# A four-layer sequence kernel: the first layer's expert product in 26 full and 8 half-and-half blocks instead of 38 full ones

## The chip, the cores and the metric

The kernel runs on one core of a Trainium2 chip. The metric is the device time of one execution in microseconds (us), as the median of the runs; less is better. The profile shows one execution. Its engines: PE is TensorE (PEld its weight loads), DVE is VectorE, ACT is ScalarE, POOL is GpSimd, and SP is SyncE, which here only issues DMAs.

## The reference

The input `x` has 128 sequences of 32 tokens with 128 features. Four layers follow one another:

```
L0: rotate neighbouring features of each sequence by its angles theta, phi
L1: e = itok_B_0_7[b] (8 experts);  h = gelu(x @ Wi[e] + bi[e])        # 128 -> 512
    y = layernorm(h @ Wo[e] + bo[e] + x) * gamma[e] + beta[e]          # 512 -> 128
L2: hid = gelu(y @ down_W.T + down_b)                                  # 128 -> 32
    eo = hid @ expert_W[domain].T + b[domain] + emb[domain]            # 16 domains, 32 -> 32
    x2 = layernorm(eo @ up_W.T + up_b + y) * gamma + beta              # 32 -> 128
L3: U_o, V_o = gram_schmidt(U), gram_schmidt(V)   # 32 columns each
    strength = sigmoid gates of the mean over tokens and of a safety score
    out = x2 + strength * ((x2 @ basis) @ basis.T[:, :R] @ resp_w.T + biases)
```

Everything is float32. The expert of each sequence is data, so the kernel sorts the sequences on the chip.

## The kernel before

**Sorting into blocks.** A block holds 4 sequences of one expert, 128 tokens, the height of a full tile. The 128 sequences are sorted by expert, and each expert's group is padded to a multiple of 4. In the worst case this takes W = (128 + 8 x 3) // 4 = 38 blocks, and the kernel always runs 38. The front computes counts, ranks and slots with small VectorE operations and small matmuls; `ohw` says which expert a block has, `ew_i` is the table from which SyncE reads the expert for each weight load, `cw_i` the place of each block in sorted order. At the end of the front six matmuls (loop over `c`, line 843) pick the bias, gamma and beta columns of each block into `vecW`.

**First layer.** `gather(k)` on GpSimd fetches four blocks of `x` by an indirect DMA; `turn_a` (ScalarE) and `turn_b` (VectorE) rotate them, `x_turn` (TensorE) transposes them, and `x_T` (ScalarE) copies them to `xT`. Then a loop over blocks `w` runs on all engines with its own offset on each:

- TensorE, in iteration `w`: `to_hidden(w)` (4 products of 128 columns into `half(w, c)`), `turn(w - 4)` (transpose of `y1`), `x_turn` in every fourth iteration, `to_tokens(w - 1)` (transpose of the residual, bias, 4 products with `Wo`). A float32 product is two instructions.
- ScalarE: `to_order(w - 4)` writes the normalised block to `x1T` in sorted order, then four Gelus of 128 columns.
- VectorE, in step `w`: `bn_stats` and `bn_aggr` of block `w - 2`, `y1` of block `w - 3`, one `turn_b`, and in the steps 0 to 31 one step of Gram-Schmidt on `U` and `V` together. That step is `stream_shuffle` of `Z` into `Zp`, a power on GpSimd (line 276), add, reciprocal, multiply, and the update of `Z` (line 669).
- GpSimd: the power of step `w`, the power of `rstd` of block `w - 2`, and a `gather` in every fourth iteration.
- SyncE: the loads of `Wi` and `Wo` of each block (256 KB each, 4 buffers), each as soon as the block that used the buffer is done. In between come a DRAM write and four reads for `dW`, the domain matrices of the second layer.

Each engine executes its queue in order; the order is written out by hand, and semaphores tie the engines together. With `POST` = 33, the work behind Gram-Schmidt is put into VectorE's steps by number: step 33 makes `Zs`, step 34 splits the domain bias `brow` into three bf16 parts (`split3(1)`), step 35 does the same for the response bias. SyncE writes the three parts of `brow` to DRAM and reads them back in another layout as `brow3`.

**Tail.** The second and third layers run over 8 groups of 16 sequences in a software pipeline over `t` from -2: `up(t)`, `expert(t + 1)`, `down(t + 2)`, `post` (the matmuls that make the 128 x 128 matrix `M` from the Gram-Schmidt result), `turn` of the last blocks, `residual`, `gate`, `back`, `response`. `expert(0)` waits for `brow3`:

```
            def expert(i):
                if i == 0:
                    pe.wait_ge(s["dW_done"], 16 * H)
                    pe.wait_ge(s["brow3_done"], 16)
```

`down`, `expert` and `up` address TensorE in tiles of 32 columns (`expert` and `up` of 32 rows as well), four or more of which can be at work at a time.

Of the kernel before, what the change touches and what calls it, by code (L numbers as in the profile page):

```python
# [5 lines left out]
def cond_seq_program(nc, x, expert1_col, expert1_row, expert2_col, angles, l1_w,  # L6
# [5 lines left out]
    B, S, D = x.shape  # L12
# [5 lines left out]
    Q = 4  # L18
    W = (B + E1 * (Q - 1)) // Q
    NSLOT = W * Q  # L20
    WP = -(-W // 4) * 4
# [4 lines left out]
    NWI = 4  # L26
# [8 lines left out]
    NSB = NB * WB * Q  # L35
    KA = 2
# [8 lines left out]
    for name, n in (("before", B), ("expert", E1), ("before8", E3), ("part3", 1), ("part", 1), ("octet", 1), ("row", 1),  # L45
                    ("windows", WP), ("slots", NSB), ("ident", NP), ("below", A), ("eye32", A), ("third", 3),
                    ("in_group", H), ("win_at", WP), ("in_block", NB), ("in_last", NB), ("unfold", NP)):
        c_at[name] = (c_n, c_n + n)
        c_n += n

    ctx = ExitStack()
    with ctx:
# [15 lines left out]
        def param(name):  # L68
# [10 lines left out]
        xT = sb("xT", [D, NB * WB, NP])  # L79
# [4 lines left out]
        oh16 = sb("oh16", [NP, WP], bf16)  # L84
# [12 lines left out]
        ohw = sb("ohw", [E3, 2, WP])  # L97
        rank = sb("rank", [B, 8])
        at = sb("at", [B, 3])
        place, place_t = sb("place", [B, NSB]), sb("place_t", [B, KA * WB * Q, SO])  # L100
        order, order_t = sb("order", [B, B]), sb("order_t", [B, H, B // H])
        ew_i, cw_i = sb("ew_i", [1, WP], i32), sb("cw_i", [1, WP], i32)
# [4 lines left out]
        vecW = sb("vecW", [D, IC + 2, W])  # L107
# [45 lines left out]
            cnt_done wcount_a wcount_done start_mm start_done base_done end_done ohw_a ohw_done rank_mm rank_done  # L153
            at_mm at_done place_done order_done gi_mm gi_done tr_mm tr_done slot_mm of_slot_done row_done by_id_done of_pos_done pos_mm rot_a rot_done xT_mm xT_done ew_mm ew_done vec_mm vec_done
            ang_a ang_b ang_c ang_d ang_e trig_done nst_done
            mm1_done gelu_done mm2_done oh16_done bo24_done bst_done mv_done ve_done rstd_done y1_done
            y1T_done x1T_done
            half_done junk_done gram_mm z_done piv_done gpow_done t0_done gadd_done grec_done t_done
# [5 lines left out]
            tanh_done st_done o_done rrow_a rsp_a rsp_b rsp_c rsp_d rsp_done out_done  # L164
# [26 lines left out]

        def window_regs(eng, name, table, top):
# [16 lines left out]
        def _(sp):  # L209
# [6 lines left out]
            for w in range(W):  # L216
                sp_load(w)
                e = sp_expert(w)

                if w == 2:  # L220
                    sp.wait_ge(s["xT_done"], 1)
                after(sp, "mm1_done", 2 * (w - NWI + 1))
                ld(sp, wi[:, w % NWI, :], l1_w[:, 0, bass.ds(e, 1), :].rearrange("p o n -> p (o n)"), f"ld_wi{w % NWI}")
                after(sp, "mm2_done", w - NWI + 1)
                ld(sp, wo[:, w % NWI, :], l1_w[:, 1, bass.ds(e, 1), :].rearrange("p o n -> p (o n)"), f"ld_wo{w % NWI}")
                if w == 9:
# [3 lines left out]
                if w == 13:  # L230
                    sp.wait_ge(s["dwd_done"], 16)
                if w in (13, 17, 21, 25):
                    h = (w - 13) // 4
# [961 lines left out]
```

## Time and profile before

| | |
|---|---|
| median of 3 runs | 154.24 us (153.79 to 154.37) |
| profiled execution, its own time | 153.78 us |
| its span in the profile | 152.0 us |
| PE, DVE, ACT, POOL busy | 94%, 73%, 66%, 63% of the span |
| mean DMA rate over the span | 184 GB/s, 28.0 MB |
| share of PE in the chain that ended last | 81% |

The span is the time from the first to the last instruction; 1.8 us of the execution lie around it. A busy share is an average over stages: the front (to 17.5 us), the block loop (to 106.2 us) and the tail (to 152.0 us) have different limits, so each stage has to be read by itself.

### The profile page before, as it was taken

How to read it: one execution, taken by the hardware profiler on the slowest of the kernel's cores; microseconds unless marked ns; L12 is line 12 of the kernel's file. 1: busy time of each engine (PE TensorE's matmuls, PEld its weight loads, DVE VectorE, ACT ScalarE, POOL GpSimd, SP SyncE). 2: the span in 40 equal slices, each digit the busy share in tenths (PEclk: the TensorE clock that was granted, in tenths of full speed). 3: DMA queues.
4: the chain of work that ended last, by engine and by line, in shares of the span. 5: the costliest groups of instructions: out<-in, count | busy, mean ns of one | idle time of the engine just before them, and what ended most of it. 6: DMA issues, size and time to landing. Idle time of an engine off the chain costs nothing.

```text
span 152.0 us, 5074 instructions
## 1 busy us (share of the span) xinstructions
PE 142.6 (94%) x1633; PEld 130.7 (86%) x1633; DVE 111.0 (73%) x534; ACT 100.4 (66%) x309; POOL 96.3 (63%) x199
## 2 busy tenths in 40 slices
PE   6889999999999999999999999999998999999940
PEld 3479999999999999998999999999776778898930
DVE  0778278787878888787987989874245877788970
ACT  3034296686786968869687787866648886668720
POOL 4262155977778878878778777433236667778752
PEclk9965559999999999999999999999999999999995
DMA  4649386799989899798988767830000000212133
GB/s 74 261 122 330 130 285 209 263 310 307 363 277 274 277 271 305 236 275 284 259 293 266 267 210 236 286 111 4 0 4 4 4 4 2 75 71 73 69 138 138
DMA packets 18157, 28.00 MB, mean 184 GB/s; under 512 B 6426, under 2 KB 6867, under 8 KB 18131
## 3 DMA queue, kind: packets, MB, share of 16 engines
q1 hardware_dynamic: 16076, 21.90, 44.8%
q0 software_dynamic: 1584, 5.24, 11.2%
q10 hardware_dynamic: 470, 0.53, 1.1%
q8 instruction: 13, 0.21, 0.6%
q14 instruction: 14, 0.11, 0.2%
HBM read 25.02 MB, written 2.65 MB: 182 GB/s over the span
## 4 chain that ended last, share of the span: by engine, by line
PE 81%; DVE 5%; DMA 4%; issue 3%; POOL 2%; ACT 2%; POOLq 1%; SPq 1%; DVEq 0%; ACTq 0%
PE bank L870 22%; PE bank L884 22%; PE bank L1019 4%; DMA wi<-in_l_w 4%; PE bank L858 3%; PE bank L1064 3%; PE bank L892 3%; PE bank L879 3%; PE bank L801 2%; PE bank L1010 2%; PE bank L1029 2%; PE bank L843 2%; ACT y L462 2%; PE bank L881 1%; POOL out L324 1%
## 5 line engine op out<-in xcount | busy, mean ns | idle before, releaser
L417 ACT ACTIVATE hT<-bank,vecW 128x128 f32<-128x128 f32 x152 | 43.4, 374 | 3.6 <-PE bank L870 3.5
L870 PE MATMUL bank<-xT,wi 128*128 128x128 f32 x304 | 42.5, 285 | 0.2 <-DMA wi<-in_l_w 0.2
L884 PE MATMUL bank<-wo,hT 128*128 128x128 f32 x304 | 42.5, 283 | 0.0
L870 PEld LDWEIGHTS bank<-xT,wi 128*128 128x128 f32 x304 | 38.6, 199 | 0.5 <-DMA wi<-in_l_w 0.4
L884 PEld LDWEIGHTS bank<-wo,hT 128*128 128x128 f32 x304 | 37.4, 194 | 0.5
L276 POOL TENSOR_TENSOR gsv<-Zp,phalf 64x1 f32<-64x1 f32 x32 | 22.8, 713 | 18.5 <-DVE Zp L642 18.3
L404 ACT ACTIVATE x1T<-bank,vecW 128x128 f32 x38 | 17.5, 461 | 18.4 <-PE bank L892 18.3
L288 POOL TENSOR_TENSOR rstd<-ve,mhalf 128x1 f32<-128x1 f32 x38 | 21.0, 552 | 3.2
L608 DVE SCALAR_TENSOR_TENSOR xr<-xg,tr,xr 128x128 f32<-128x128 f32 x40 | 16.6, 426 | 0.8 <-ACT xr L365 0.8
L657 DVE TENSOR_SCALAR y<-bank,mv,rstd 128x128 f32<-128x128 f32 x38 | 15.1, 397 | 0.6 <-POOL rstd L288 0.6
L311 POOL TENSOR_TENSOR ln2s<-ln2s,mhalf 128x4 f32<-128x4 f32 x8 | 8.2, 1024 | 10.5 <-DVE ln2s L750 10.5
L264 POOL DMA_INDIRECT xg<-in_x,gi x10 | 10.3, 1029 | 7.0 <-DVE gi L565 3.5
L738 DVE BATCH_NORM_STATS2 bst<-bank 128x6 f32<-128x128 f32 x32 | 7.1, 285 | 9.6 <-PE bank L1019 9.6
L638 DVE BATCH_NORM_STATS2 bst<-bank 128x6 f32<-128x128 f32 x38 | 10.8, 285 | 3.2 <-PE bank L884 3.1
L462 ACT ACTIVATE y<-bank,ln2s 128x128 f32<-128x128 f32 x32 | 12.0, 460 | 1.0 <-POOL ln2s L314 1.0
L285 POOL TENSOR_SCALAR ve<-mv 128x1 f32<-128x1 f32 x38 | 7.3, 192 | 7.2 <-DVE mv L645 7.2
L661 DVE TENSOR_SCALAR gsv<-gsv 64x1 f32<-64x1 f32 x32 | 4.6, 145 | 9.2 <-POOL gsv L276 6.2
L892 PE MATMUL bank<-cst,y 128*128 128x128 f32 x38 | 10.8, 285 | 0.1
L879 PE MATMUL bank<-cst,xT 128*128 128x128 f32 x38 | 10.5, 277 | 0.0
L324 POOL DMA_INDIRECT out<-x2k,row_i x8 | 8.2, 1026 | 3.3 <-DVE x2k L731 2.0
L669 DVE SCALAR_TENSOR_TENSOR Z<-Zp,gsv,Z 64x64 f32<-64x64 f32 x32 | 8.9, 277 | 1.1
L666 DVE TENSOR_SCALAR gsv<-gsv 64x1 f32<-64x1 f32 x32 | 8.5, 265 | 1.2
(214 smaller groups left out, 268.5 us busy)
## 6 DMA issues: line engine op xcount, KB each, us to landing
wi<-in_l_w SPq DMA_DIRECT2D x38, 256.0 KB, 3.9
wo<-in_l_w SPq DMA_DIRECT2D x38, 256.0 KB, 3.4
prm<-in_params SPq DMA_DIRECT2D x1, 852.5 KB, 6.1
dw_by_batch<-dG SPq DMA_DIRECT2D x1, 512.0 KB, 5.2
dW<-dw_by_batch SPq DMA_DIRECT2D x4, 128.0 KB, 4.5
cst<-in_const_f ACTq DMA_DIRECT2D x1, 193.5 KB, 6.1
cst<-in_const_f ACTq DMA_DIRECT2D x1, 182.0 KB, 2.6
xg<-in_x,gi POOLq DMA_INDIRECT x10, 4.4
```

The costliest lines, as they stand in the source:

```text
L276: pool.tensor_tensor(gsv[:, 0:1], Zp[:, w:w + 1], phalf[0:2 * A, :], ALU.pow)\
L288: pool.tensor_tensor(rstd[:, p:p + 1], ve[:, p:p + 1], mhalf[:, 0:1], ALU.pow)\
L404: act.activation(x1T[:, :, bass.ds(at_w, Q * SO)], T1[:, 0:NP].rearrange("p (g k) -> p g k", g=G), ACT.Identity, scale=vecW[:, IC, w:w + 1 ...
L417: act.activation(hT[:, w % 2, c * NP:(c + 1) * NP], half(w, c), ACT.Gelu, bias=vecW[:, c, w:w + 1]).then_inc(s["gelu_done"], 1)
L462: last = act.activation(y2[:, p, g * D:(g + 1) * D], UP[p][:, g * D:(g + 1) * D], ACT.Identity, scale=ln2s[:, r, 1, g:g + 1], bias=ln2s[:, ...
L608: dve.scalar_tensor_tensor(parts4(xr, k % 2)[:, :, o], parts4(xg, k)[:, :, i_], tr[:, k, c:c + 1], parts4(xr, k % 2)[:, :, o], ALU.mult, A ...
L638: dve.bn_stats(bst[:, v % 2, :], OT[v % 3][:, 0:NP]).then_inc(s["bst_done"], 1)
L657: dve.tensor_scalar(y1[:, u % NY, :], OT[u % 3][:, 0:NP], mv[:, u % 2, 0:1], rstd[:, u % 2:u % 2 + 1], ALU.subtract, ALU.mult).then_inc(s[ ...
L870: last = mm(half(w, c), wi[:, w % NWI, c * D:(c + 1) * D], xT[:, w, :], start=True, stop=True)
L879: mm(OT[w % 3][:, 0:NP], xT[:, w, :], ident, is_transpose=True, start=True, stop=False)
L884: last = mm(OT[w % 3][:, 0:NP], hT[:, w % 2, c * NP:(c + 1) * NP], wo[:, w % NWI, c * D:(c + 1) * D], start=False, stop=(c == IC - 1))
L892: pe.transpose(T1[:, 0:NP], y1[:, w % NY, :], ident).then_inc(s["y1T_done"], 1)
```

## The change

Each expert's group is cut into full blocks of 4 sequences without padding, and what is left over is padded to a multiple of 2 and cut into half blocks of 2 sequences. Two half blocks, of the same or of different experts, make one block of 128 tokens. In the worst case there are NF = 26 full blocks of one expert and NH = 16 half blocks, so W is 34, and there are 42 weight loads instead of 38. If there are more full groups than 26, the rest go as half blocks too.

- In the last 8 blocks both products run in tiles of 32 columns of the array: `to_hidden` as 32 products of 64 columns, `to_tokens` as 16 of 128 and a bias product for each quarter. ScalarE runs 8 Gelus of 64 columns and two half `to_order` for each.
- The weight buffers are 8 instead of 4, with a rule `behind` by which the loads may run ahead: 4 blocks at first, up to 8 from load 26 on.
- The front is reordered: the index of the first gather is computed before that of the second; the slots of the first 24 blocks before the rest; the tables of the half blocks come in a second part, for which some 30 small VectorE operations are added. `keep_warm` runs once, not twice; the `keep_busy` groups are gone but for one, now with 512-column bf16 operands, behind `x_turn(0)`.
- `by_order`, the Gram matrix and the last slots move on TensorE from ahead of block 0 to behind `to_hidden(0)`; `rows_out` behind `to_tokens(0)`. VectorE has `slots_of(1)` ahead of its loop.
- In the tail, `residual(0)` is issued in iteration -2 instead of -1, and each `post` one iteration later, behind `turn`.
- `POST` and the steps that hang on it are as before. Several semaphores are merged into counting ones (`ang_step`, `gs_step`, `rsp_step`).

```diff
+    NF = (B - E1 * (Q - 1)) // Q
+    NH = (B - NF * Q + E1) // 2
+    NH += NH % 2
+    W = NF + NH // 2
+    LW = NF + NH
+    LP = -(-LW // 4) * 4
+    REST = NF * Q
...
+    NWI = 8
...
+        def load_of(w, h=0):
+
+            return w if w < NF else NF + 2 * (w - NF) + h
+
+        def window_of(l):
+
+            return l if l < NF else NF + (l - NF) // 2
+
+        def gelus(i):
+
+            return (IC // 2) * (i + 1) if i < 2 * NF else IC * NF + IC * (i - 2 * NF + 1)
...
+                behind = 4 + max(0, min(NWI - 4, (l - 10) // 4))
+                w = max(window_of(max(0, l - NWI)), window_of(l) - behind)
+                free = (l >= NWI or l >= behind) and w >= 0
+                if free:
+                    sp.wait_ge(s["mm1_done"], 2 * (w + 1))
+                ld(sp, wi[:, l % NWI, :], l1_w[:, 0, bass.ds(e, 1), :].rearrange("p o n -> p (o n)"), f"ld_wi{l % NWI}")
+                if free:
+                    sp.wait_ge(s["mm2_done"], w + 1)
+                ld(sp, wo[:, l % NWI, :], l1_w[:, 1, bass.ds(e, 1), :].rearrange("p o n -> p (o n)"), f"ld_wo{l % NWI}")
...
+            f, hh = slice(0, NF), slice(NF, LP)
+            dve.tensor_scalar(ohw[:, 0, f], const("windows", E3)[:, f], cnt[:, 2:3], None, ALU.is_ge)
+            step(dve.tensor_scalar, rest[:, 0:1], cnt[:, 2:3], -1.0, float(NF), ALU.mult, ALU.add)
...
+            slots_of(0)
             dve.wait_ge(s["ew_mm"], 1)
-            dve.tensor_copy(ew_i[:, :], bk[5][0:1, 0:WP]).then_inc(s["ew_done"], 1)
...
 
                 for _ in range(n):
-                    mm(bk[0][:, 0:NP], zeros[:, 0:NP], zeros[:, 0:NP], start=True, stop=True)
+                    mm(bk[0][:, :], brow3[:, 0, :], brow3[:, 0:4, :].rearrange("p i n -> p (i n)"), start=True, stop=True)
 
             pe.wait_ge(s["zeros_done"], 1)
-            keep_warm(2)
+            keep_warm(1)
...
-            keep_busy(2)
-
-            pe.wait_ge(s["place_done"], 1)
...
+            mm(bk[5][0:1, 0:NF], const("part", E1), ohw[0:E1, 0, 0:NF], start=True, stop=True).then_inc(s["ew_mm"], 1)
+            pe.wait_ge(s["rest_step"], 7)
+            mm(bk[4][0:E3, 504:505], const("before8", E1), rest[0:E1, 4:5], start=True, stop=True).then_inc(s["rest_mm"], 1)
+            pe.wait_ge(s["of_slot_done"], 1)
...
+            pe.wait_ge(s["rest_step"], 16)
+            pe.wait_ge(s["at_done"], 1)
+            mm(bk[6][:, 2:7], oh1r[0:E1, :], alt[0:E1, :], start=True, stop=True).then_inc(s["alt_mm"], 1)
+            pe.wait_ge(s["ohw_done"], 2)
...
+            mm(bk[5][0:1, 128:128 + LP - NF], const("part", E1), ohw[0:E1, 0, NF:LP], start=True, stop=True)
+            mm(bk[5][0:1, 192:192 + NH], rest[0:E1, 12:13], ohw[0:E1, 0, NF:LW], start=True, stop=True)\
+                .then_inc(s["ew_mm"], 1)
...
             for c in range(IC + 2):
                 rows_c = bi_s[:, c * D:(c + 1) * D] if c < IC else (g_s, be_s)[c - IC]
-                last = mm(bk[4][:, c * W:(c + 1) * W], rows_c, ohw[0:E1, 0, 0:W], start=True, stop=True)
+                if c == 0:
+                    pe.wait_ge(s["ohw_done"], 2)
+                last = mm(bk[4][:, c * LP:(c + 1) * LP], rows_c, ohw[0:E1, 0, :], start=True, stop=True)
             last.then_inc(s["vec_mm"], 1)
...
-            keep_busy(2)
+
+            def gram():
+
+                pe.wait_ge(s["gi_done"], 1)
+                for m in range(2):
+                    last = mm(bk[6][A * m:A * m + A, 0:A], uv_s[:, m * A:(m + 1) * A], uv_s[:, m * A:(m + 1) * A],
...
+                last.then_inc(s["gram_mm"], 1)
...
+                    if w < NF:
+                        last = mm(half(w, c), wi[:, w % NWI, c * D:(c + 1) * D], tokens(w), start=True, stop=True)
+                    else:
+                        for h in range(2):
+                            for j in range(4):
+                                a = c * D + A * j
+                                last = mm(half(w, c)[A * j:A * j + A, h * NP // 2:(h + 1) * NP // 2],
+                                          wi[:, load_of(w, h) % NWI, a:a + A], xT[:, 2 * w + h, :], start=True, stop=True)
...
+                else:
+                    for j in range(4):
+                        l = load_of(w, j // 2)
+                        mm(o[A * j:A * j + A, 0:NP], oh16[:, l:l + 1].broadcast_to([NP, A]), bo24[:, 2, :], start=False,
+                           stop=False, skip_group_check=True)
+                    for c in range(IC):
+                        pe.wait_ge(s["gelu_done"], gelus(2 * w - 1) + 2 * (c + 1))
+                        for j in range(4):
+                            l, a = load_of(w, j // 2), c * NP + A * j
+                            last = mm(o[A * j:A * j + A, 0:NP], hT[:, w % 2, a:a + A], wo[:, l % NWI, c * D:(c + 1) * D],
+                                      start=False, stop=(c == IC - 1), skip_group_check=True)
...
             x_turn(0)
-            by_order()
+            keep_busy(2)
             pe.wait_ge(s["tr_done"], 1)
-            pe.wait_ge(s["gi_done"], 2)
+            pe.wait_ge(s["gi_done"], KA + 1)
             for w in range(W + 1):
                 if w < W:
                     to_hidden(w)
...
                 if w == 0:
-                    rows_out()
+                    by_order()
+                    gram()
+                    pe.wait_ge(s["place_done"], KA + 2)
+                    mm(bk[3][0:NSB - NSF, 0:7], place[:, NSF:NSB], ang[:, 6:13], start=True, stop=True).then_inc(s["slot_mm"], 1)
+                if w == 1:
+                    pe.wait_ge(s["of_slot_done"], 2)
+                    mm(bk[3][:, 64:64 + 7 * (NB - KF)], const("unfold", NSB - NSF),
...
+                        .then_inc(s["tr_mm"], 1)
...
+                if w == 1:
+                    rows_out()
...
-                if t <= 2:
-                    post(t + 3)
                 if t < 1:
                     turn(W - 1 + t)
+                if t == -2:
+                    residual(0)
+                if -1 <= t <= 3:
+                    post(t + 2)
...
-                if 0 <= t + 1 < NQ:
+                if 1 <= t + 1 < NQ:
                     residual(t + 1)
```

## Rows read from the trace of the kernel before

**Rows 1.** Timeline, one step of VectorE's loop (start us, us, engine, line, operation).

```profile
75.18 0.28 DVE L638 BATCH_NORM_STATS2 bst<-bank 128x6 f32<-128x128 f32 x1
75.40 0.21 DVE L642 STREAM_SHUFFLE Zp<-Z 64x64 f32<-64x64 f32 x1
...
75.69 0.76 POOL L276 TENSOR_TENSOR gsv<-Zp,phalf 64x1 f32<-64x1 f32 x1 [0.48 <-DVE Zp L642]
...
77.36 0.28 DVE L638 BATCH_NORM_STATS2 bst<-bank 128x6 f32<-128x128 f32 x1
```

**Rows 2.** Timeline, GpSimd in a step with a gather.

```profile
79.75 1.03 POOL L264 DMA_INDIRECT xg<-in_x,gi  x1 [0.17 <-issue]
...
80.80 0.59 POOL L276 TENSOR_TENSOR gsv<-Zp,phalf 64x1 f32<-64x1 f32 x1
```

**Rows 3.** Timeline, the end of `y1` and the transpose that reads it.

```profile
85.26 0.40 DVE L657 TENSOR_SCALAR y<-bank,mv,rstd 128x128 f32<-128x128 f32 x1
...
85.72 0.33 PE L892 MATMUL bank<-cst,y 128*128 128x128 f32 x1
```

**Rows 4.** Timeline, the end of the front and the first steps.

```profile
11.27 2.78 PE L843 MATMUL bank<-ohw,prm 8*128 8x38 f32 x12
...
15.25 1.06 PE L858 MATMUL bank<-cst,xr 128*128 128x128 f32 x4
...
17.48 2.07 PE L870 MATMUL bank<-xT,wi 128*128 128x128 f32 x8
...
18.23 0.21 DVE L642 STREAM_SHUFFLE Zp<-Z 64x64 f32<-64x64 f32 x1
...
23.42 0.28 DVE L638 BATCH_NORM_STATS2 bst<-bank 128x6 f32<-128x128 f32 x1
```

**Rows 5.** The chain that ended last: `x_turn(7)` and the last block's product (start, us).

```profile
78.95 0.44 PE bank L858 x4
...
105.28 0.95 PE bank L884 x8
```

**Rows 6.** Timeline, products in tiles: `up`, `expert`, `down`.

```profile
109.55 1.08 PE L1019 MATMUL bank<-prm,eo 32*32 32x128 f32 x32
...
110.73 0.45 PE L998 MATMUL bank<-hid,dW 32*32 32x32 f32 x32
...
111.11 0.43 PE L979 MATMUL bank<-x1T,prm 128*32 128x128 f32 x8
```

**Rows 7.** Timeline, ScalarE: one block's `to_order` and Gelus.

```profile
99.79 0.46 ACT L404 ACTIVATE x1T<-bank,vecW 128x128 f32 x1 [0.58 <-PE bank L892]
...
100.14 1.13 ACT L417 ACTIVATE hT<-bank,vecW 128x128 f32<-128x128 f32 x4
```

**Rows 8.** Busy us by engine; the last three columns are granted clock, DMA share, GB/s.

```profile
40.00:50.00 10.00, 10.00 (x92) 9.94 (x91) 8.45 (x47) 7.96 (x27) 7.37 (x19) 1.00 0.98 295
...
80.00:90.00 10.00, 9.96 (x89) 9.66 (x88) 8.46 (x43) 7.95 (x27) 7.72 (x18) 1.00 0.82 265
```

**Rows 9.** Timeline, step 34, the round trip of `brow`, and `expert(0)`.

```profile
96.15 0.30 DVE L638 BATCH_NORM_STATS2 bst<-bank 128x6 f32<-128x128 f32 x1
...
98.01 0.21 DVE L513 CAST bparts<-brest 32x128 bf16<-32x128 f32 x1
...
99.21 0.42 SPq L174 DMA_DIRECT2D domain_bias_parts<-bparts  x1
...
101.52 0.39 SPq L174 DMA_DIRECT2D brow<-domain_bias_parts  x1
...
107.22 0.24 PE L993 MATMUL bank<-in_group,brow 128*32 128x128 bf16 x4 [0.21 <-ACT hid L453]
```

**Rows 10.** TensorE's busy us, then granted clock, DMA share, GB/s.

```profile
22.00:23.00 1.00, 1.00 (x9) 0.74 0.52 193
...
146.00:147.00 1.00, 0.03 (x1) 1.00 0.00 0
...
148.00:149.00 1.00, 0.00 (x0) 0.91 0.58 221
```

More of the change, by code:

```diff
@@ new lines, in _ @@
+            step(dve.tensor_scalar, alt[:, 2:4], alt[:, 0:2], -1.0, rest[:, 5:6], ALU.mult, ALU.add, need=14)
+            dve.wait_ge(s["ohw_a"], 2)
+            dve.tensor_tensor(ohw[:, 0, hh], ohw[:, 0, hh], ohw[:, 1, hh], ALU.mult).then_inc(s["ohw_done"], 1)
+            dve.wait_ge(s["tr_done"], 1)
+            dve.tensor_scalar(gi[:, KA:KF], bk[2][:, 7 * KA + 6:7 * KF:7], const("octet"), None, ALU.add).then_inc(s["gi_done"], 1)
+            dve.wait_ge(s["pad_zero"], 1)
+            dve.wait_ge(s["ohw_done"], 2)
@@ new lines, in _, with turn_b @@
+            dve.tensor_copy(oh16[0:E3, :], ohw[:, 0, :]).then_inc(s["oh16_done"], 1)
+            def turn_b(k, r):
+                o, i_, c = ((0, 1, 2), (1, 0, 0), (2, 3, 3), (3, 2, 1))[r]
+                dve.wait_ge(s["rot_a"], 2 * k + r // 2 + 1)
+                dve.scalar_tensor_tensor(parts4(xr, k % 2)[:, :, o], parts4(xg, k)[:, :, i_], tr[:, k, c:c + 1],
+                                         parts4(xr, k % 2)[:, :, o], ALU.mult, ALU.add).then_inc(s["rot_done"], 1)
+            for r in range(4):
+                turn_b(0, r)
@@ L859, in x_turn, with tokens @@
                 last.then_inc(s["xT_mm"], 1)
+            def tokens(w):
+                return xT[:, 2 * w:2 * w + 2, :].rearrange("p h x -> p (h x)")
             def to_hidden(w):
-                pe.wait_ge(s[f"ld_wi{w % NWI}"], 16 * (w // NWI + 1))
+                for h in range(1 if w < NF else 2):
+                    l = load_of(w, h)
+                    pe.wait_ge(s[f"ld_wi{l % NWI}"], 16 * (l // NWI + 1))
                 if w % WB == 0:
@@ L867, in to_hidden @@
                     if c % 2 == 0:
-                        after(pe, "gelu_done", 2 * (2 * w + c // 2 - 2))
-                    last = mm(half(w, c), wi[:, w % NWI, c * D:(c + 1) * D],
-                              xT[:, w, :], start=True, stop=True)
+                        before = 2 * w + c // 2 - 3
+                        if before >= 0:
+                            pe.wait_ge(s["gelu_done"], gelus(before))
+                    if w < NF:
+                        last = mm(half(w, c), wi[:, w % NWI, c * D:(c + 1) * D], tokens(w), start=True, stop=True)
+                    else:
+                        for h in range(2):
+                            for j in range(4):
+                                a = c * D + A * j
+                                last = mm(half(w, c)[A * j:A * j + A, h * NP // 2:(h + 1) * NP // 2],
+                                          wi[:, load_of(w, h) % NWI, a:a + A], xT[:, 2 * w + h, :], start=True, stop=True)
                     if c % 2 == 1:
```

373 lines of the change are left out of this document (219 added, 154 removed).

## The prediction

> **What bounds the kernel now.** I read the busy shares first (the table above): TensorE is busy for 94% of the span, VectorE for 73%. That names TensorE, but a share is an average. So I went to the timeline of a middle stretch and followed one step of VectorE's loop. Each of the first 32 steps carries one step of Gram-Schmidt: shuffle, a power on GpSimd, three small operations, the update of `Z`. It is a closed ring, for the next step can't begin before `Z` is updated: from `bn_stats` to `bn_stats` 77.36 - 75.18 = 2.18 us, of which the shuffle at 75.40 and the power at 75.69 to 76.45 are the first half [rows 1]. TensorE needs 2.23 us a block on average. When GpSimd issues a gather at the time of the shuffle (79.75), the power begins at 80.80, 1.05 us after the shuffle instead of 0.29; as it is then 0.17 us shorter itself, the step is 0.6 us longer [rows 2]. The ring is thus as long as TensorE's work, and in the second half it leads: TensorE's transpose `turn` starts at 85.72, 0.06 us after `y1` of the step is written [rows 3]. So TensorE saturates the loop, and the Gram-Schmidt ring is a second bound just behind it. A change that starts the ring later delays the loop, however much TensorE is relieved.
>
> **The front.** Before, `x_turn(0)` ran at 15.25 to 16.31, `by_order` from there to 17.48, then the first block; VectorE began its loop at 18.23 and step 2 at 23.42 [rows 4]. TensorE's products for `vecW` took 2.78 us ahead of this (11.27 to 14.05) [rows 4]. In the new order these products wait for the second half of `ohw`, some 24 more small VectorE operations at about 0.1 us; I put their start at 11.9 (half a microsecond later) and their end at 14.6. Two `keep_busy` groups ahead of `x_turn` go, so it runs at 14.6 instead of 15.25, the copy `x_T(0)` takes 0.65 after it, and the first block starts at about 16.5, 1.0 us earlier. But `by_order` and the Gram matrix now come behind that block on TensorE's queue: 16.5 + 2.07 (block at the low clock [rows 4]) + 1.17 (`by_order`, 16.31 to 17.48) + 0.3 + about 1.1 for VectorE's copies and `slots_of(1)` = 21.2 for the start of VectorE's loop, 3.0 us later than before. Some 0.6 us come back, because in step 1 VectorE waited for ScalarE's `turn_a(1)`, which is then long done. So step 2 begins 2.4 us later; if the clock rises sooner, thanks to the denser start, 0.8 less. I take **+2.0 us**, and it reaches the end of the full blocks undiminished, since the ring is the bound there [rows 3]. Bounds: -1.0 (ring never binds, the earlier first block counts) and +2.6.
>
> **26 + 8 instead of 38 blocks.** The 26 full blocks stay. From `x_turn(7)` at 78.95 to the end of the last block at 106.23 there are 27.3 us now [rows 5]. Afterwards this stretch holds one `x_turn` 0.44, the full second half of block 25 (1.1), seven rounds of half blocks of P each, another `x_turn` with its two mode changes (0.55), and the last second half (1.25): 3.3 + 7P. For TensorE, P: the second product is 32 instructions of 128 columns in 32-column tiles, as in `up`, which took 1.08 us with its latency; the first is 64 instructions of 64 columns, the same sum, about 0.95; `turn`, transpose and bias 0.25 [rows 6]. A change between full array and tiles costs about 0.10 us: `down` starts at 111.11, the 32x32 products before it ran from 110.73 to 111.18 with the last one's own latency of 0.19, so their last began at 110.99 [rows 6]. Two a round: P = 2.3. For ScalarE: four Gelus of 128 columns take 1.13; eight of 64 columns cost between 1.13 and 2.0 us (eight at today's spacing of 0.25); with no row for this width I take the middle, 1.55. Two half `to_order` instead of one of 0.46: 0.6, upper bound 0.92 [rows 7]. ScalarE is at 1.6 to 2.9, likeliest 2.2. Both engines together: P = 2.35 (2.2 to 2.9). The stretch is 19.8 us: **-7.5 us** (-8.6 to -3.7).
>
> For the tiles a page speaks against the change. In the trace 32 products of 32 columns in tiles take 0.45 us with latency [rows 6], some 8 ns each. The Trainium skill (TensorE: Matmul & The Clock Gate, on the 56 ns gap) says that start-to-start never falls below about 25 ns; by that the 64 small products would take 1.6 us, P about 3.0, and the stretch would save only 3 us. The row disagrees with this for tiles, so the sum goes by the row.
>
> **Weights.** 42 loads of 512 KB instead of 38, and 16 of them for the last 8 rounds, 1 MB each 2.35 us = 446 GB/s. The DMA engines moved 295 GB/s at a share of 0.98 (with the small packets of `dW`) and 265 at 0.82, which makes 300 to 325 when full [rows 8]. Eight buffers let the loads run up to 8 ahead, by one more each four blocks; this needs some 25% more traffic just where the share is 0.98, so part of the lead is not built. With loads up to 30 landed when block 26 begins, 11 are left, 5.8 MB, 18 us at 325 GB/s, and they are needed within 17 us. I take **+0.5 us** (0 to +3).
>
> **The tail.** `expert(0)` waits for `brow3`, which VectorE splits in step 34 (POST + 1), SyncE writes to DRAM and reads back. The step number did not change, but the blocks end at 34 now instead of 38. So the cover of four blocks is gone: step 34 begins when block 32 is finished, 1.3 us before the last block ends. From `bn_stats` (96.15) to the end of the split (98.22) it took 2.07 us; the write was issued at 99.21 and the read at 101.52, 2.3 us; the read I take to last as long [rows 9]. -1.3 + 2.1 + 2.3 + 2.3 = 5.4 us after the last block, where `expert(0)` started 1.0 us after it (107.22 against 106.23) [rows 5, 9]. Behind it on TensorE's queue are `down(1)`, `post`, `turn` and all of the tail, which starts as one chain. **+4.4 us** (+3.5 to +5.5). `residual(0)` and `post` move away from between `expert(0)` and `up(0)`, 2.33 us apart now [rows 6, 9]; what stays there takes 1.5, but the three products of `post(2)` come into the next round: **-0.5 us** (-0.9 to 0).
>
> **The clock.** TensorE then stands idle for some 4.5 us. The granted clock fell at 148.8, after the last matmul at 146.0, so 3 us without work were enough; at the front it stayed at half (1.2 GHz) until 22.5, 5 us after the first block began [rows 10]. A clock that falls in the stall and comes back 4 to 5 us after `expert(0)` doubles about 2 us of TensorE's work on the chain `expert(0)`, `up(0)`: **+2.1 us** (0 to +3).
>
> **Sum.** +2.0 - 7.5 + 0.5 + 4.4 - 0.5 + 2.1 = +1.0 us. On the profiled execution, 153.78 us (span 152.0 and 1.8 around it), that is 154.8; on the median of the runs, 154.24, it is **155.2 us**. A difference under 0.5%, 0.8 us, can't be told from none: the likeliest outcome is just on the slower side.
>
> **Rivals.**
> 1. *The clock holds, or its loss falls in waits of the other engines.* For it: in the tail TensorE waits for ScalarE anyway. Against: the drop after 3 us [rows 10]. All else as above: 155.2 - 2.1 = 153.1, faster; it decides from a clock loss under 1.3 us on. Chance 0.25.
> 2. *The `brow3` round trip is hidden or the late ring doesn't bind.* If `expert(0)` starts 1 us after the last block, stall and clock loss go: 148.7. If only the ring is harmless, 152 to 153. For it: TensorE's own work is as long as the ring, and the wait that shows it is thin, 0.06 us. Against: [rows 3, 9]. Chance 0.13.
> 3. *The half blocks are dear*: P at 2.9 through ScalarE, or the weights late by 3 us. 155.2 + 3.9 = 159.1, or 157.7. For it: the DMA share of 0.98 [rows 8]. Against: the tiled rows and the load lead. Chance 0.2.
> 4. *The floor of 25 ns per product holds in tiles.* P = 3.0, 159.8. The tiled products speak against it [rows 6]: 0.02. The page named above is what would make it so.
>
> The forecast itself (stall and lost clock, cheap half blocks) has 0.4, with its own range 153.8 to 156.8. A range of 151.0 to 158.0 leaves out half of rival 2 and the upper part of 3 and 4. Faster by over 0.5%: 0.21 of rival 1, 0.11 of rival 2, 0.02 of the forecast, 0.34. Within: 0.25, from the lower part of the forecast and the edge of rival 1. Slower: 0.41.
>
> **What the profile of the changed kernel should show.** `Zp` shuffled first near 21 instead of 18.2; `turn` waiting for `y1` in blocks 18 to 26; `x_turn(7)` near 81; half-block rounds of 2.35 us; the last block ending near 101; `bparts` written only after block 32; TensorE idle for over 4 us ahead of `expert(0)`, and the granted clock at half a few microseconds after. It would be wrong if `expert(0)` follows the last block within 2 us, if the clock row stays at full speed, or if the half-block rounds take over 2.6 us.

## The result and the profile after

The changed kernel takes 162.27 us (median of 4, 161.25 to 163.48) against 154.01 us for the kernel before on the same chip: 1.0539 times the time, 95% interval 1.045 to 1.0628. The forecast was 155.2 us with a range of 151.0 to 158.0. Executions of one kernel can differ by up to 4%, so every ratio and interval here goes by the executions within 1.5% of that kernel's shortest, while the medians are those of all of them. The profiled execution took 162.94 us and has a span of 160.9, against 152.0.

I split the span at three instructions of TensorE: the start of `x_turn(7)`, the end of the last block's second product (start plus duration of its row), and the start of `expert(0)`.

| us | before | forecast | after |
|---|---|---|---|
| start of `x_turn(7)` | 78.8 | +2.0 | 81.0 (+2.2) |
| from there to the end of the last block | 27.4 | -7.0 | 27.9 (+0.5) |
| from there to `expert(0)` | 1.0 | +4.4 | 3.7 (+2.7) |
| `expert(0)` to the end | 44.8 | +1.6 | 48.3 (+3.5) |
| span | 152.0 | +1.0 | 160.9 (+8.9) |

The front first, in the timeline of TensorE and VectorE, the counterpart of [rows 4].

```profile
11.33 2.78 PE L967 MATMUL bank<-ohw,prm 8*128 8x44 f32 x12
14.06 1.12 PE L987 MATMUL bank<-cst,xr 128*128 128x128 f32 x4
...
15.95 2.05 PE L1006 MATMUL bank<-xT,wi 128*128 128x128 f32 x8
...
20.36 0.21 DVE L757 STREAM_SHUFFLE Zp<-Z 64x64 f32<-64x64 f32 x1
...
25.51 0.28 DVE L753 BATCH_NORM_STATS2 bst<-bank 128x6 f32<-128x128 f32 x1
```

The first block starts 1.5 us earlier, the first shuffle 2.1 us later (18.23 before) and step 2 2.1 us later (23.42), and 2.2 us of that are still there at `x_turn(7)`.

Next the chain of work that ended last, from `x_turn(7)` to `expert(0)` (start, us, what), the counterpart of [rows 5].

```profile
81.17 0.44 PE bank L987 x4
...
85.20 0.78 PE bank L1011 x53
85.97 1.63 issue
87.61 0.41 PE bank L1011 x11
...
91.08 1.79 issue
92.87 0.90 PE bank L1039 x25
...
99.81 1.67 issue
...
106.28 0.93 PE bank L1039 x32
...
109.33 1.46 DMA domain_bias_parts<-bparts
...
110.80 1.73 DMA brow<-domain_bias_parts
...
112.61 0.30 PE bank L1161 x4
```

The rows marked issue are what the forecast had no word for. TensorE stops in the middle of a group of like products (53 of 64 done, then 11 more) and waits for no semaphore that the profile shows. With one of 0.21 us at 96.55 these gaps make 5.30 us. Between the first and the second lie 126 weight load and product pairs (11 + 1 + 1 + 4 + 32 + 64 + 1 + 1 + 4 + 7), and as many to the third. The chain passes from 106.28 to the split, since that waits for block 32 alone; the last block's product follows behind it, in TensorE's timeline:

```profile
87.95 0.33 PE L1047 MATMUL bank<-cst,y 128*128 128x128 f32 x1
...
88.39 1.05 PE L1039 MATMUL bank<-wo,hT 128*32 128x128 f32 x32
89.26 1.07 PE L1011 MATMUL bank<-xT,wi 128*32 128x64 f32 x64
90.26 0.33 PE L1047 MATMUL bank<-cst,y 128*128 128x128 f32 x1
...
104.65 1.09 PE L1011 MATMUL bank<-xT,wi 128*32 128x64 f32 x32 [0.44 <-ACT hT L470]
...
107.38 0.30 PE L1047 MATMUL bank<-cst,y 128*128 128x128 f32 x1 [0.23 <-ACT x1T L446]
...
107.80 1.14 PE L1039 MATMUL bank<-wo,hT 128*32 128x128 f32 x32
...
112.61 0.30 PE L1161 MATMUL bank<-in_group,brow 128*32 128x128 bf16 x4 [2.45 <-DMA brow<-domain_bias_parts]
```

A round without a gap is short: `turn` starts at 87.95 and again at 90.26, 2.31 us. ScalarE's part of such a round, the counterpart of [rows 7]:

```profile
88.68 1.73 ACT L470 ACTIVATE hT<-bank,vecW 128x64 f32<-128x64 f32 x8
90.62 0.46 ACT L434 ACTIVATE x1T<-bank,vecW 128x128 f32<-128x128 f32 x1 [0.21 <-PE bank L1047]
```

Instructions come over DMA queues of their own. One of them shows in the list of queues for the stretch from 85 to 86 us, at whose end the first gap begins (packets, MB, share of the 16 engines):

```profile
q1 hardware_dynamic: 134, 0.23, 62.4%
q8 instruction: 1, 0.02, 5.9%
```

Over the whole span this instruction queue has 17 packets and 0.28 MB instead of 13 and 0.21, 16 KB each; the changed kernel has 576 more products on TensorE (2209 against 1633), 4.6 times 126, so I take this queue for TensorE's. The packets fit the gaps one by one (us):

| packet of the instruction queue starts | 85.30 | 90.39 | 94.55 | 98.89 |
|---|---|---|---|---|
| and has landed | 86.24 | 91.32 | 95.53 | 100.23 |
| TensorE goes on behind its gap | 87.61 | 92.87 | 96.77 | 101.48 |
| later than the landing by | 1.4 | 1.6 | 1.2 | 1.3 |

The weights are no part of these gaps: of each half block the second load has landed before the first product starts, for the last block 0.6 us before (102.99 against 103.59).

Last the windows: busy us of TensorE, its weight loads, VectorE, ScalarE and GpSimd, then granted clock, DMA share, GB/s, the counterpart of [rows 8, 10].

```profile
80.00:90.00 10.00, 8.37 (x339) 7.47 (x335) 7.72 (x41) 7.50 (x31) 6.39 (x16) 1.00 0.80 268
90.00:100.00 10.00, 7.81 (x288) 6.33 (x277) 5.27 (x28) 6.86 (x30) 4.42 (x12) 1.00 0.74 233
110.00:115.00 5.00, 2.55 (x56) 1.49 (x58) 1.88 (x10) 1.75 (x6) 0.55 (x1) 0.74 0.06 13
115.00:120.00 5.00, 5.00 (x85) 3.51 (x78) 1.41 (x10) 2.69 (x11) 1.21 (x2) 0.50 0.02 5
120.00:125.00 5.00, 5.00 (x99) 3.60 (x102) 2.01 (x11) 2.48 (x10) 0.98 (x1) 0.74 0.00 0
```

TensorE was busy for 9.96 of the ten microseconds from 80 in [rows 8] and is for 8.37 now, though the DMA share is no higher. Behind the stall the clock stands at half (1.2 GHz) where it was at full.

### The profile page after: what moved, and what is told of

Read it like the earlier page. It is cut to its first block, busy times and chain, and to the rows that moved or that the text cites. A ratio compares the mean times of both kernels' runs of the same rounds, so it can differ in the third digit from the quotient of the medians.

```text
span 160.9 us, 6197 instructions
## 1 busy us (share of the span) xinstructions
PE 140.5 (87%) x2209; PEld 122.7 (76%) x2209; DVE 109.4 (68%) x546; ACT 101.0 (63%) x327; POOL 93.6 (58%) x190
## 4 chain that ended last, share of the span: by engine, by line
PE 47%; DVE 19%; POOL 17%; issue 8%; DMA 4%; ACT 1%; POOLq 1%; SPq 0%; ACTq 0%; DVEq 0%
POOL gsv L305 9%; PE bank L1187 5%; PE bank L1011 5%; PE bank L1028 4%; PE bank L1006 4%; PE bank L1039 4%; PE bank L1232 3%; PE bank L1047 3%; POOL xg L293 3%; DVE Z L784 2%; DVE gsv L781 2%; PE bank L1178 2%; DVE Zp L757 2%; DMA ang<-in_angles 2%; PE bank L1197 2%
## 5 line engine op out<-in xcount | busy, mean ns | idle before, releaser
L465 ACT ACTIVATE hT<-bank,vecW 128x128 f32<-128x128 f32 x104 | 29.8, 373 | 5.7 <-PE bank L1006 5.5
L1006 PE MATMUL bank<-xT,wi 128*128 128x128 f32 x208 | 29.8, 289 | 0.3 <-DMA wi<-in_l_w 0.3
L1028 PE MATMUL bank<-wo,hT 128*128 128x128 f32 x208 | 29.4, 285 | 0.0
L1006 PEld LDWEIGHTS bank<-xT,wi 128*128 128x128 f32 x208 | 26.9, 203 | 1.4 <-issue 0.8
L1028 PEld LDWEIGHTS bank<-wo,hT 128*128 128x128 f32 x208 | 25.9, 196 | 0.3
L434 ACT ACTIVATE x1T<-bank,vecW 128x128 f32<-128x128 f32 x26 | 11.9, 459 | 15.4 <-PE bank L1047 15.4
L470 ACT ACTIVATE hT<-bank,vecW 128x64 f32<-128x64 f32 x64 | 14.4, 336 | 0.0
L1011 PE MATMUL bank<-xT,wi 128*32 128x64 f32 x512 | 9.9, 220 | 3.9 <-issue 3.3
L1011 PEld LDWEIGHTS bank<-xT,wi 128*32 128x32 f32 x512 | 8.6, 110 | 4.8 <-issue 3.9
L1039 PE MATMUL bank<-wo,hT 128*32 128x128 f32 x256 | 9.2, 274 | 2.0 <-issue 2.0
```

Of the source, the lines that this page charges most:

```text
L465: act.activation(hT[:, w % 2, c * NP:(c + 1) * NP], half(w, c), ACT.Gelu, bias=vecW[:, c, w:w + 1]).then_inc(s["gelu_done"], 1)
L470: act.activation(hT[:, w % 2, c * NP:(c + 1) * NP][:, cols], half(w, c)[:, cols], ACT.Gelu, bias=vecW[:, c, l:l + 1]).then_inc(s["gelu_don ...
L1006: last = mm(half(w, c), wi[:, w % NWI, c * D:(c + 1) * D], tokens(w), start=True, stop=True)
L1011: last = mm(half(w, c)[A * j:A * j + A, h * NP // 2:(h + 1) * NP // 2], wi[:, load_of(w, h) % NWI, a:a + A], xT[:, 2 * w + h, :], start=Tr ...
L1028: last = mm(o[:, 0:NP], hT[:, w % 2, c * NP:(c + 1) * NP], wo[:, w % NWI, c * D:(c + 1) * D], start=False, stop=(c == IC - 1))
L1039: last = mm(o[A * j:A * j + A, 0:NP], hT[:, w % 2, a:a + A], wo[:, l % NWI, c * D:(c + 1) * D], start=False, stop=(c == IC - 1), skip_grou ...
```

## The experiments

Theory: three costs add up, the gaps in the half blocks because TensorE's instructions arrive late, the `brow3` stall with the clock that it costs, and the late ring. Rivals: late weights, ScalarE, or the tiled products themselves. The table has all runs, with the same three marks. The expectations call 107.2 us the end of the last block; it is that of block 32, as said above, and the last ends at 108.9.

| kernel | median us | times the kernel before | `x_turn(7)` | to the last block's end | to `expert(0)` | to the end |
|---|---|---|---|---|---|---|
| before | 154.0 to 155.1 | 1 | 78.8 | 27.4 | 1.0 | 44.8 |
| changed | 162.27 | 1.054 | 81.0 | 27.9 | 3.7 | 48.3 |
| 1: 64-column tiles | 157.05 | | 80.9 | 23.9 | 3.8 | 47.1 |
| 2: no late loads | 156.79 | 1.013 | 80.1 | 23.7 | 3.7 | 47.2 |
| 3: before, 32-column tiles | 161.36 | 1.042 | 78.9 | 33.0 | 0.9 | 44.7 |
| 4: early split | 159.80 | 1.029 | 80.5 | 28.6 | 3.4 | 45.6 |
| 5: as 3, no late loads | 159.18 | 1.034 | 79.7 | 31.4 | 0.9 | 44.8 |
| 6: busy in the stall | 160.02 | 1.036 | 80.2 | 27.9 | 5.4 | 44.3 |
| 7: front back | 160.70 | 1.037 | 79.2 | 28.0 | 3.7 | 48.2 |
| 8: early split and `hb2` | 156.26 | 1.006 | 80.2 | 27.9 | 1.2 | 44.3 |
| 9: as 1, hidden product whole | 161.10 | 1.033 | 82.5 | 26.3 | 3.6 | 45.6 |
| 10: all repairs, 64-column tiles | 150.81 | 0.967 | 79.3 | 22.9 | 1.1 | 44.2 |
| 11: as 10, hidden product whole | 153.73 | 0.994 | 80.0 | 26.2 | 1.1 | 44.3 |
| 12: as 11, no late loads | 154.28 | 0.997 | 79.8 | 26.2 | 1.1 | 44.3 |

**1. 64-column tiles.** Half as many products of twice the width, in both products of the half blocks.

```diff
-for j in range(4):
-    a = c * D + A * j
-    last = mm(half(w, c)[A * j:A * j + A, cols_h],
-              wi[:, load_of(w, h) % NWI, a:a + A], ...)
+for j in range(2):
+    a = c * D + 2 * A * j
+    last = mm(half(w, c)[2 * A * j:2 * A * j + 2 * A, cols_h],
+              wi[:, load_of(w, h) % NWI, a:a + 2 * A], ...)
```

> The half blocks in tiles of 64 columns instead of 32: the same columns streamed, half the instructions. Theory (TensorE's instructions come late, once per some 126 pairs of weight load and product, because their fetch waits behind the weight loads): the idle stretches of 1.6 to 1.8 us inside a group of products become rarer and shorter, since a stretch of instructions then lasts about 5 us instead of 2.8; the last block ends 4 to 6 us earlier than 107.2, and the time is 156 to 158 us. Rival 1 (ScalarE's 8 Gelus and 2 half copies set the round): ScalarE's work is unchanged, so the rounds and the time stay within 1 us of 162.3. Rival 2 (the weights come late): unchanged as well.

Measured: 157.05 us (median of 4). One execution took 153.52 us and the other three, the profiled one among them, 156.60 to 157.53, so there is no ratio with an interval. In the profile the stretch to the end of the last block is 4.0 us shorter. One gap is left on TensorE:

```profile
97.48 1.15 PE L1011 MATMUL bank<-xT,wi 128*64 128x64 f32 x32 [2.13 <-issue]
```

It stands ahead of a block's first product. That product needs two weight loads. The chain has the first landing at 96.05; the second was issued at 90.82, and the list of DMA issues gives its time to landing (size, us):

```profile
wi<-in_l_w SPq DMA_DIRECT2D x1, 256.0 KB, 6.6
```

It landed at 97.39, 0.09 us before the product. So the gaps inside the groups go with the number of instructions, and the late weights come out from behind them.

**2. No late loads.** SyncE issues no load from number 30 on and TensorE doesn't wait for them, so that part of the result is left out.

```diff
 for l in range(LW):
+    if l >= 30:
+        continue
```

> The changed kernel without its last 12 weight loads (30 to 41); the last blocks compute with the weights that happen to lie in the buffers, so the output is not the reference's. The instruction count is unchanged. Theory of the late instruction fetch: with the weight traffic gone from about 78 us on, the fetch is quick, the idle stretches of 1.6 to 1.8 us shrink to 0.2 or 0.3, as after 104 us in the changed kernel, and the last block ends 5 to 6 us earlier. Rival 1 (ScalarE or the tiles themselves set the round): rounds of 3.2 us on average stay. If the sheer number of instructions were too much for the fetch even with the DMA engines free, the stretches would stay as well.

Measured: 156.79 us, ratio 1.013 (1.0036 to 1.0224). The same instructions, the DMA engines nearly empty. The waits of TensorE put down to issue (us in total, times, longest), and the window:

```profile
PE bank L1014 <- issue: 0.8, 2, 0.5
...
PE bank L1043 <- issue: 0.6, 1, 0.6
```

```profile
90.00:100.00 10.00, 9.20 (x375) 7.85 (x366) 5.24 (x29) 7.54 (x33) 4.50 (x13) 1.00 0.02 6
```

1.4 us in three gaps where the changed kernel has 5.3. So the loads make 3.9 us of the gaps, and 1.4 stay without any load. TensorE goes on 1.2 to 1.5 us behind the landing of an instruction packet here too. What differs is when the next packet starts: 1.1 to 1.4 us after TensorE has gone on, against 1.4 to 2.8 us in the changed kernel.

**3. The kernel before in 32-column tiles.** Its last 8 blocks keep their one expert and their loads, and only the form of the products changes: 64 and 32 small ones instead of 8 and 8.

```diff
-last = mm(half(w, c), wi[:, w % NWI, c * D:(c + 1) * D], xT[:, w, :], ...)
+for h in range(2):
+    for j in range(4):
+        a = c * D + A * j
+        last = mm(half(w, c)[A * j:A * j + A, cols_h], wi[:, w % NWI, a:a + A], xT[:, w, cols_h], ...)
```

> The kernel before with one part of the change: the last 8 of its 38 full blocks run in the 32-column tiles (64 products of 64 columns and 16 of 128, as in a half block), with one expert, one weight load a block and four Gelus of 128 columns. Theory of the late fetch: the weight traffic in blocks 30 to 37 is one load a block and ends at 99 us, so only the first of these blocks meet a loaded queue; one or two idle stretches of 1 to 1.7 us, time 154.5 to 157. Rival 1 (tiles or mode changes dear in themselves): all eight rounds grow alike, by 0.5 us or more each, 158 or more. If the count of instructions costs nothing without the double loads: within 0.8 us of the kernel before.

Measured: 161.36 us, ratio 1.0419 (1.0324 to 1.0514), more than was expected. Without a second expert, a late ring or a `brow3` stall, tiles alone cost 5.6 us between the marks. The chain has 2.46 us in five gaps; the longest:

```profile
103.97 0.78 PE bank L878 x55
104.74 1.03 issue
105.77 0.33 PE bank L878 x9
```

A clean round is 2.31 us instead of 2.11, which makes 1.6 us for 8 blocks: the time is in the rival's range, but the rounds don't grow by its 0.5 us each. The remaining 1.5 us I can't place one by one.

**4. The split of the bias rows early.** In VectorE's step 28 instead of 34, and its store ahead of load 39 instead of behind the last load, 41.

```diff
-if w == POST + 1:
+if w == 28:
     dve.wait_ge(s["bias_done"], 1)
     split3(1, brow[:, :], brest, bparts)
```

> The changed kernel with the split of the domain bias in VectorE's step 28 instead of 34 and its DRAM write ahead of load 39. As predicted in the step on the tail: expert(0) starts 1 to 1.5 us after the last block instead of 5.4, TensorE has no idle stretch, the granted clock stays at full speed, and the time falls by 4.2 (stall) + 3.5 (clock) = 7.5 to 8 us, to about 154.5. Rival (other work of step 33 to 36 or the last y1 is late as well, so the stall only changes its name): less than 4 us. If the clock falls for another reason than this stall: 4.2 us less only.

Measured: 159.80 us, ratio 1.0294 (1.02 to 1.0388), 2.5 us less, well short of what the theory had. `expert(0)` starts no earlier, at 112.47. The `brow3` wait is gone, but ScalarE's `hid(0)` now ends the wait, the rival:

```profile
111.96 0.37 ACT L511 ACTIVATE hid<-bank,db4s 128x128 f32<-128x128 f32 x1 [2.53 <-DVE hb L825]
```

`hb2` sits in VectorE's step 36, behind the last `y1`; in the changed kernel it ran at 111.84, hidden by the DMA leg beside it. The gain came from TensorE's clock, which fell less far (0.82 from 115 to 120 us instead of 0.50).

**5. The same as 3 without late loads.** The loads of blocks 30 to 37 are left out, as in 2.

```diff
 for w in range(W):
+    if w >= 30:
+        continue
```

> The kernel before with its last 8 blocks in 32-column tiles, now with no weight load for blocks 30 to 37 (these blocks multiply with the weights that the buffers still hold, so their part of the result is left out). Theory, TensorE's instructions arrive late while the weight loads run: the gaps inside the groups of small products (2.46 us in five gaps between 94 and 110 us with the loads) shrink to the size that they have in the half-block kernel without late loads (0.35 to 0.6 us each, 1.4 us in three), the end of the last block comes 1 to 2 us earlier than with the loads, and the time is about 2 us lower, 159 to 160 us. Rival, the gaps belong to the count of the products alone and not to the loads: gaps and time stay, 161 us.

Measured: 159.18 us, ratio 1.034 (1.0271 to 1.0409); 1.5 us less between the marks, and the gaps fall from 2.46 to 1.4 us. The theory holds, with a smaller effect than in 2. The longest gap hardly shrinks, from 1.03 to 0.88 us, so the number of instructions alone is enough for it.

**6. TensorE kept busy in the stall.** Five products of 512 columns whose result isn't used.

```diff
 if i == 0:
+    for _ in range(5):
+        mm(bk[7][:, :], ident, xg[:, 0, :], start=True, stop=True)
     pe.wait_ge(s["dW_done"], 16 * H)
     pe.wait_ge(s["brow3_done"], 16)
```

> The changed kernel with five float32 products of 512 columns on TensorE, into the spare bank, ahead of the wait for brow3 in the stall of 5.4 us. They compute nothing that is used. The stall itself stays. Theory, about 2 to 3 us of the tail's 48.3 us are the clock that fell during the stall (up(0) took 1.86 us instead of 1.08): the granted clock stays at 1.00 from 110 to 123 us and the time is 2 to 3 us lower, 159.5 to 160.5 us. Rival, the tail is set by VectorE and GpSimd and the clock costs nothing there: the clock stays up and the time stays at 162 us, or the products delay expert(0) and it is longer.

Measured: 160.02 us, ratio 1.036 (1.0295 to 1.0426).

```profile
110.00:115.00 5.00, 5.00 (x59) 2.28 (x61) 1.15 (x6) 1.71 (x5) 0.00 (x0) 1.00 0.04 8
115.00:120.00 5.00, 5.00 (x159) 3.81 (x159) 1.90 (x13) 3.55 (x13) 1.21 (x2) 1.00 0.02 5
```

The clock stays at 1.00, `expert(0)` comes 1.7 us later after the last block than in the changed kernel, and all behind it takes 44.3 instead of 48.3 us. In this pair of traces the lost clock cost 4.0 us. It isn't always as much: experiments 1, 2, 7 and 9 have the same stall of 3.6 to 3.8 us and take 47.1, 47.2, 48.2 and 45.6 us behind it, so the cost is 1.3 to 4.0 us.

**7. The front alone put back.** `by_order` and `gram` ahead of block 0 in place of the busy products, and `slots_of(1)` from ahead of VectorE's loop into its step 1.

```diff
 x_turn(0)
-keep_busy(2)
+by_order()
+gram()
```

> The changed kernel with the front alone put back: sorting by domain and the products of U and V stand ahead of block 0 again instead of behind it, and slots_of(1) in VectorE's step 1 instead of ahead of the loop. Theory, the first elimination step comes about 2 us earlier, the ring stays bound to it up to the last elimination, and x_turn(7) comes at 79 instead of 81.2 us: the time is about 2 us lower, 160 to 160.5 us. Rival, the late weights or the late instructions of the half blocks absorb it, and the end of the last block stays at 107.2 us: 162 us.

Measured: 160.70 us, ratio 1.0373 (1.0297 to 1.0448). `x_turn(7)` comes 1.8 us earlier and the other three stretches stay. Part of the 1.8 us is the clock of the front: it rose at 23.6 us in the changed kernel's trace, but at 17.1 to 17.8 in those of experiments 2, 4, 6 and 8, which have the same front and reach `x_turn(7)` at 80.1 to 80.5. Against these the old front gains 0.9 to 1.3 us. The ring binds, as forecast: from the first shuffle to the 25th it takes 57.1 to 57.2 us in 13 of the 14 traces, wherever it starts (57.7 in experiment 9).

**8. Early split and early `hb2`.**

```diff
+if w == 29:
+    dve.tensor_scalar(hb2[:, :], gb2, 0.5, None, ALU.mult).then_inc(s["hb2_done"], 1)
```

> The changed kernel with the split of the bias rows in VectorE's step 28 and its store ahead of load 39, as before, and also the halved gate bias (hb2), for which hid(0) waited in VectorE's step 36, moved to step 29. With the early split alone expert(0) still came 3.3 us behind the last block, by the wait of hid(0) for hb2. Theory, with both gone nothing else holds expert(0): it starts within 1.5 us of the end of the last block, the clock does not fall, and the time is 5 to 7 us below the changed kernel, 155.5 to 157.5 us. Rival, another wait of VectorE's last steps takes its place, and the time stays at that of the early split alone, 159.8 us.

Measured: 156.26 us (154.34 to 158.03, 10 runs), ratio 1.0064 (1.0013 to 1.0115). With both waits gone `expert(0)` starts 1.2 us after the last block and the tail has the 44.3 us of experiment 6.

**9. The hidden product whole.** As 1, but the half blocks' first product as 16 products of the full 128 rows and 64 columns.

```diff
 for h in range(2):
-    for j in range(2): ...
+    last = mm(half(w, c)[:, cols_h], wi[:, load_of(w, h) % NWI, c * D:(c + 1) * D], xT[:, 2 * w + h, :], ...)
```

> The changed kernel with the half blocks' output product in 64-column tiles as in the first experiment, and their hidden product without tiles: each chunk is one product of 128 rows and 64 columns per half, so a half block issues 16 products there instead of 64, and 16 instead of 32 in the output product. Front, bias and split stay as in the changed kernel. Theory, TensorE's instructions come too slowly for a stream of small products, and a third of the instructions leaves no gap put down to issue over 0.5 us in the half blocks; then the last weights set the end (in 64-column tiles the last hidden product waited until 97.5 us, 1.4 us behind the landing of its weights at 96.05), the last block ends at 102 to 103.5 us and the time is 156 to 157.5 us, with nearly nothing over the 64-column tiles. Rival, the weights are not the limit: the end comes 2 us earlier than with 64-column tiles and the time is 154.5 to 155.5 us.

Measured: 161.10 us, ratio 1.0327 (1.0251 to 1.0403). No gap to issue is left between 76 and 112 us, and yet it is slower than 1. By line, from 84 to 104 us (busy us, mean ns of one), then the chain:

```profile
L1009 PE MATMUL bank<-xT,wi 128*128 128x64 f32 x100 | 12.5, 277 | 0.0
L1009 PEld LDWEIGHTS bank<-xT,wi 128*128 128x128 f32 x100 | 11.7, 191 | 1.0 <-issue 1.0
```

```profile
80.80 1.73 PE bank L1009 x16
```

Sixteen products in 1.73 us are 108 ns each, as much as a product of 128 columns in the full blocks (8 in 0.89 us), so halving the columns of data gained nothing. From the third half block on it is 1.93 us, 121 ns each; the 0.2 us between them I can't place. I take the weight load of 128 columns for the bound, as it is what the two forms share. The Trainium skill (TensorE: Matmul & The Clock Gate, LDWEIGHTS) gives a weight load as its columns over 1.2 in ns, an estimate of 107 for 128; the 108 ns agree with it. Both expectations missed this.

**10 to 12. All repairs.** Front, split, `hb2` and 64-column tiles together; the same with the hidden product whole; and that without late loads (part of the result left out). The edits are those above.

> The changed kernel with everything undone that cost time, the two expert blocks kept: front as before, split of the bias rows in step 28 with its store ahead of load 39, hb2 in step 29, half blocks in 64-column tiles. From the parts measured singly (the front 1.6 us, the two early steps 6.0 us, 64-column tiles 5.2 us, which overlap where the weights become the limit) the sum is 12.8 us at most off 162.3 us: theory 151 to 153 us, 1 to 2% below the kernel before. Rival, the late weights and ScalarE's Gelus of the half blocks take the gain back: 153.5 to 155 us, no difference from the kernel before.

Measured: 150.81 us (149.18 to 153.31, 6 runs), ratio 0.967 (0.961 to 0.973). From the middle of its chain:

```profile
87.33 0.88 PE bank L1041 x16
88.20 0.93 PE bank L1013 x32
89.14 0.26 PE bank L1049
...
93.79 1.08 issue
```

The stretch is 22.9 us instead of 27.9 and all other marks are back: the idea of the change is worth 3.3% once its side costs are undone. Gaps of 1.68 us are left, at 91, 94 and 97.5 us, each ahead of a block's first product, and they are late weights: the second loads of these blocks landed at 91.13, 94.78 and 97.72, and each product starts 0.09 us later. None of them ends 1.2 to 1.6 us behind an instruction packet.

> The same repairs, and the half blocks' hidden product without tiles (16 products of 64 columns instead of 32). Theory, the weights or ScalarE set the last blocks: the time is within 0.5 us of the 64-column version, 151 to 153 us. Rival, the instructions still come late in 64-column tiles: 1 to 2 us below it.

Measured: 153.73 us, ratio 0.994 (0.989 to 0.999), outside both expectations. It is 2.9 us above experiment 10 by the medians and 4.0 by the spans of the profiles (151.6 and 147.6):

```profile
87.90 1.93 PE bank L1011 x16
```

1.93 us, or 1.99, in six of the eight half blocks and 1.73 in the first two, for what takes 0.93 us in 64-column tiles at its shortest: the slow form of experiment 9.

> The same as the one before, without the weight loads 30 to 41 (blocks that need them multiply with what the buffers hold, so their part of the result is left out). What is left between the two is what the late weights cost once instructions, bias and front are out of the way. Theory, 1 to 2 us (the last hidden product no longer waits for its weights): 150 to 151.5 us. Rival, ScalarE is the limit of the half blocks (eight Gelus of 64 columns in 1.74 us and two more of 0.40 us on each round): under 0.5 us.

Measured: 154.28 us, ratio 0.997 (0.99 to 1.004). Nothing changes: with TensorE this slow the loads are in time, so the run says nothing of the late weights in experiment 10.

## Why the prediction was wrong

- **The ring and the front: right.** +2.0 forecast, +2.2 in the profiled execution; undone, -0.9 to -1.8 (experiment 7). Where the clock rose early the front cost 1.3 to 1.7 us, close to the 0.8 less that the working allows for that.
- **26 + 8 blocks: the step that failed.** It priced the stretch at 3.3 + 7P with P = 2.35, -7.5 us, and with the weights -7.0; it came out at +0.5. P was right only for a round without a gap, 2.31 us. The working looked at what each engine does in a round and took for granted that the instructions are there; a round has 100-odd pairs of them instead of 20. The gaps are 5.3 us, 3.9 of them only while the loads run (experiment 2), and none is left with half the products or fewer (experiments 1 and 9). Of the other 2.2 us some 1.75 lie in the last round and the last second product, 5.35 us from 103.59 to 108.94 where the sum has 2.35 + 1.25. TensorE waits for ScalarE there ([0.44 <-ACT hT] and [0.23 <-ACT x1T]), which the sum left out; these waits are less than half of the 1.75. The rest is spread over the rounds beside a gap.
- **Rival 3** (half blocks dear) had the sign and 157.7 to 159.1 us, but by other causes: eight Gelus took 1.73 us (1.55 assumed), and no weight was late while the gaps stood in front. **Rival 4**, the floor of 25 ns a product, is out: 64 products take 0.89 us in the chain, 14 ns each.
- **Weights, +0.5:** nothing in the changed kernel, where the gaps gave them time. With the gaps gone they cost 2.1 us in experiment 1 and 1.7 in experiment 10, inside the stated 0 to +3. **Rivals 1 and 2** are out: the clock fell, and both the ring and the `brow3` trip bound.
- **The `brow3` tail: mechanism right, size off.** +4.4 forecast, +2.7 measured. The split waits for block 32 and the store and load follow, but it was done 0.4 us after the last block instead of 0.8, and the two legs took 1.46 and 1.73 us instead of 2.3 each. Undoing it alone moved the wait to `hb2` (experiment 4); with both it is gone (experiment 8).
- **`residual` and `post`, -0.5:** measured -0.5 (44.8 to 44.3 at full clock, experiments 6 and 8).
- **The clock: mechanism right, size off.** +2.1 forecast, +4.0 in the profiled execution (48.3 against 44.3) and 1.3 to 4.0 over five traces with this stall. The forecast had the clock back 4 to 5 us after `expert(0)`; in the profiled execution it stands at half from 115 to 120 and at 0.74 in the window after.

The misses are +0.2, +7.5, -1.7 and +1.9 us, together 7.9, the difference between +1.0 and +8.9.

That the gaps are the fetch of instructions is an inference, but a close one. All 32 gaps of over 0.15 us without a known releaser, in the eight traces whose last 8 blocks run in 32-column tiles, end 1.2 to 1.6 us behind the landing of a packet of the instruction queue, with weight loads or without; the gaps ahead of late weights in experiment 10 don't. Between the gaps of the changed kernel lie 126, 126 and 125 pairs; 252 instructions to a packet of 16,384 bytes would be 65 bytes each (an estimate). The gaps grow with other DMA traffic, which starts the next packet later, and go with the number of instructions. No run changed the fetch itself. The Trainium skill (DMA: Bandwidth & Descriptors, Queues, rings and completion order) has each DMA engine take turns between queues a packet at a time, which is how an instruction packet would come behind packets of weights; no run here isolates that.

## What to carry to other kernels

When an edit multiplies the number of instructions on an engine, price their delivery too: here TensorE stopped every 126 pairs of weight load and product, for up to 1.8 us while the weight loads ran, and tiles of 64 columns were the better form. Whole products of 128 columns had no such gaps, but were slower in themselves (experiment 9). Move work that hangs on a step number along with the loop's end, and ask for every such step who waits for it next; the second wait hid behind the first. A stall ahead of a dense chain of products costs its clock as well as its length: 3.7 us of stall cost 1.3 to 4.0 us more behind it.

## What the runs showed of the hardware

- Products back to back at full clock: 128-column weights 111 to 119 ns each with 128 columns of data (8 in 0.89 or 0.95 us) and 108 to 124 with 64 (16 in 1.73 to 1.99 us); 64-column tiles 29 ns (32 in 0.93 us); 32-column tiles with 64 columns of data 14 ns (64 in 0.89 us).
- Eight Gelus of 64 columns took 1.73 us, four of 128 columns 1.13 [rows 7]; so halving the width costs 0.6 us a block.
- A write to DRAM of 24 KB and its way back took 1.46 and 1.73 us with the DMA engines nearly idle; under the weight loads the same write took 5.5 us (experiment 10).
- Instructions came in packets of 16 KB on a DMA queue, one for some 126 pairs of weight load and product, and behind each gap TensorE went on 1.2 to 1.6 us after one had landed.
